# A graph kernel in three passes: z transposed by accumulating transposes, z and y in 2 KB pieces, edge products of pass two in high and low parts

## What was changed

The product with root2 in pass one is made transposed, in one product of 512 columns, and added by VectorE to a transposed copy of x in SBUF (xT, made by ScalarE); z is stored transposed, and pass two loads it in 2 KB pieces and adds it with four accumulating transposes. The high part of xT is now made by GpSimd, and the sums of pass one take windows and one-hot matrix as they are in float32. y is stored in 2 KB pieces, its rows in another order, and rows_of_y computes the places at which pass three gathers them; pass three stores its output in pieces of 512 bytes. The edge products of pass two go over high and low parts. Windows of pass two are loaded three steps ahead, with a lag of 9.

```diff
+    def place(self):
+
         return self.i * (UNROLL * self.size) + self.size * self.c
...
-        z_tab = nc.dram_tensor("z_tab", (N, D), F32).ap()
-        y_tab = nc.dram_tensor("y_tab", (N, D), F32).ap()
+
+        z_tab = nc.dram_tensor("z_tab", (NODE_GROUPS * NODES, D), F32).ap()
+
+        y_tab = nc.dram_tensor("y_tab", (NODE_GROUPS * NODES, D), F32).ap()
...
-        onehot_r = edgeT_lo[:, :, :].rearrange("p k (u q) -> p k u q", u=U)
-        window_hi, window_lo = [t[:, :, :].rearrange("p k (u f) -> p k u f", u=U) for t in (aggT_hi, aggT_lo)]
-        node_hid = sb("node_hid", [P, 2, 2, NODES])
+        xT = node_hid[:, :, :, :].rearrange("p k m n -> p (k m) n")
...
+        def in_order(t):
+
+            return t.rearrange("p t (j u) -> p u (t j)", u=U)
...
+                        pool.wait_ge(s_xT, n.done(1))
                         pool.wait_ge(s_win[n.slot(4)], n.landed(16 * U, 4))
                         pool.tensor_tensor(rel_all[:, bass.ds(n.number * U, U)], window1[:, n.slot(4), :, DEST],
                                            starts[:, bass.ds(n.number * U, U)], ALU.subtract)
-                        pool.tensor_copy(inv_all[:, bass.ds(n.number * U, U)], window1[:, n.slot(4), :, INV])
-                        pool.tensor_copy(window_hi[:, n.slot(2), :, :], window1[:, n.slot(4), :, 0:D]).then_inc(s_dr, 1)
+                        pool.tensor_copy(inv_all[:, bass.ds(n.number * U, U)], window1[:, n.slot(4), :, INV]).then_inc(s_dr, 1)
+                        pool.tensor_copy(nodeT_hi[:, n.slot(2), :], xT[:, n.slot(4), :]).then_inc(s_hi, 1)
...
-                            pe.wait_ge(s_lo, n.back(1).done(1))
+                            pe.wait_ge(s_xT, n.back(1).done(1))
...
-                            pe.matmul(spread(sums, t), window_hi[:, n1.slot(2), t, :], onehot_r[:, n1.slot(2), t, :], start=False, stop=False)
-                            mm = pe.matmul(spread(sums, t), window_lo[:, n1.slot(2), t, :], onehot_r[:, n1.slot(2), t, :],
+                            mm = pe.matmul(spread(sums, t), window1[:, n1.slot(4), t, 0:D], onehot[:, n1.slot(2), t, :],
...
-                        for u in range(U):
-                            mm = pe.matmul(tiles(bank[7])[:, u, :], x1T[:, n2.slot(2), u * P:(u + 1) * P], r2[:, :], start=True, stop=True)
-                        mm.then_inc(s_r2, 1)
+                        pe.matmul(bank[7][:, :], r2[:, :], x1T[:, n2.slot(2), :], start=True, stop=True).then_inc(s_r2, 1)
...
-                        if n.follows(2):
-                            act.wait_ge(s_ag, n.back(2).done(1))
+                        if n.follows(4):
+                            act.wait_ge(s_z, n.back(4).done(1))
                         act.wait_ge(s_T, n.done(1))
-                        act.activation(nodeT_hi[:, n.slot(2), :], bank[3][:, :], ACT.Copy).then_inc(s_hi, 1)
+                        act.activation(xT[:, n.slot(4), :], bank[3][:, :], ACT.Copy).then_inc(s_xT, 1)
...
-                    store_nodes(act, n.back(4), z_tab, four_nodes, z, s_z, s_pz)
+                    store_nodes(act, n.back(4), z_tab, four_nodes, z, s_z, s_pz, placed=True)
...
+                        rows_of_y(dve)
...
-                        dve.tensor_tensor(z[:, n3.slot(4), :, :], tiles(bank[7]), node_in[:, n3.slot(8), :, :], ALU.add).then_inc(s_z, 1)
+                        dve.tensor_tensor(in_order(z[:, n3.slot(4), :, :]), tiles(bank[7]),
+                                          xT[:, n3.slot(4), :].rearrange("p (u j) -> p u j", u=U), ALU.add).then_inc(s_z, 1)
...
-                        make_onehot(dve, n, node_iota_u, s_ag, onehot_r)
-                        dve.tensor_tensor(window_lo[:, n.slot(2), :, :], window1[:, n.slot(4), :, 0:D], window_hi[:, n.slot(2), :, :],
-                                          ALU.subtract).then_inc(s_oh, 1)
+                        make_onehot(dve, n, node_iota_u, s_ag, onehot).then_inc(s_oh, 1)
                         dve.wait_ge(s_hi, n.done(1))
-                        dve.tensor_tensor(nodeT_lo[:, n.slot(2), :], bank[3][:, :], nodeT_hi[:, n.slot(2), :], ALU.subtract).then_inc(s_lo, 1)
+                        dve.tensor_tensor(nodeT_lo[:, n.slot(2), :], xT[:, n.slot(4), :], nodeT_hi[:, n.slot(2), :], ALU.subtract).then_inc(s_lo, 1)
...
-            e = ConvEdges("conv2", x1_tab, w2, messages[1], mess)
+            e = ConvEdges("conv2", x1_tab, w2, messages[1], mess, w2_hi, w2_lo)
...
-            LAG = 8
+            LAG = 9
...
-                    e.store(sp, g.back(3))
-                    load_windows(sp, n.back(-2), messages[1], window, s_win, s_ag, e.s_put if joined else None)
+                    load_windows(sp, n.back(-3), messages[1], window, s_win, s_ag, e.s_put if joined else None)
+                    e.store(sp, g.back(2))
...
-                        pe.matmul(sums[:, :], ident[:, :], node_in[:, n.slot(8), :, :].rearrange("p u f -> p (u f)"),
-                                  start=False, stop=False)
+                        for u in range(U):
+                            pe.matmul(tiles(sums)[:, u, :], node_in[:, n.slot(8), u, :], ident[:, :], start=False, stop=False, is_transpose=True)
...
-                    load_nodes(act, n.back(-3), z_tab, tile_nodes, s_x, s_ag)
-                    store_nodes(act, n.back(4), y_tab, tile_nodes, done, norm.s_y, s_put)
+                    load_nodes(act, n.back(-3), z_tab, four_nodes, s_x, s_ag, placed=True)
+                    store_nodes(act, n.back(4), y_tab, four_nodes, done, norm.s_y, s_put, placed=True)
...
+                    e.low_T(dve, g)
...
-                    load_nodes(sp, n.back(-3), y_tab, four_nodes, s_x, s_T)
+                    load_nodes(sp, n.back(-3), y_tab, four_nodes, s_x, s_T, placed=True)
...
-                    store_nodes(sp, n.back(5), out, four_nodes, done, norm.s_y, s_put)
+                    store_nodes(sp, n.back(5), out, tile_nodes, done, norm.s_y, s_put)
...
+                    fetch_sources(pool, g.back(-1), s_idx, s_eT, src_y)
...
-                            mm = pe.matmul(spread(bank[4], t), window[:, n.slot(4), t, :], onehot[:, n.slot(2), t, :], start=True, stop=True)
+                            mm = pe.matmul(tiles(bank[4])[:, t, :], window[:, n.slot(4), t, :], onehot[:, n.slot(2), t, :], start=True, stop=True)
...
-                        make_weighted_onehot(dve, n, node_iota_u, s_oh, s_ag)
+                        make_weighted_onehot(dve, n, node_iota, s_oh, s_ag)
...
+                act.activation(w2_hi[:, :, :], w2[:, :, :], ACT.Copy)
...
+        def rows_of_y(dve):
+
+            every = slice(None), slice(None), slice(None)
+            dve.tensor_scalar(src_row[every], src_all[every], FULL * NODES, FULL * NODES - FIRST_LAST, ALU.is_ge, ALU.mult).then_inc(s_b2, 1)
+            dve.wait_ge(s_b2, 6)
+            dve.tensor_tensor(src_row[every], src_row[every], src_all[every], ALU.add).then_inc(s_b2, 1)
+            dve.wait_ge(s_b2, 7)
+            dve.tensor_scalar(src_tile[every], src_row[every], 7, U - 1, ALU.logical_shift_right, ALU.bitwise_and).then_inc(s_b2, 1)
+            dve.tensor_scalar(src_y[every], src_row[every], P - 1, 2, ALU.bitwise_and, ALU.logical_shift_left).then_inc(s_b2, 1)
+            dve.wait_ge(s_b2, 9)
+            dve.tensor_tensor(src_y[every], src_y[every], src_tile[every], ALU.bitwise_or).then_inc(s_b2, 1)
+            dve.tensor_scalar(src_row[every], src_row[every], -NODES, None, ALU.bitwise_and).then_inc(s_b2, 1)
+            dve.wait_ge(s_b2, 11)
+            dve.tensor_tensor(src_y[every], src_y[every], src_row[every], ALU.bitwise_or).then_inc(s_y_rows, 1)
...
+            dve.tensor_tensor(w2_lo[:, :, :], w2[:, :, :], w2_hi[:, :, :], ALU.subtract)
```

More of the change, by code:

```diff
@@ L78, in base @@
         return self.i * (UNROLL * self.size) + self.size * self.c
+    def place(self):
+        return self.i * (UNROLL * self.size) + self.size * self.c
 def build(nc, x, src, dst, edge_attr, edge_weight, W1, root1, b1, W2, root2, b2,
@@ L178, in build @@
         src_all = sb("src_all", [P, G + 1, V], I32)
+        src_y = sb("src_y", [P, G + 1, V], I32)
+        src_tile = sb("src_tile", [P, G + 1, V], I32)
+        src_row = sb("src_row", [P, G + 1, V], I32)
         u_all = sb("u_all", [P, G, V])
@@ L196, in build @@
         w1_hi, w1_lo = sb("w1_hi", [P, 2, D], F32R), sb("w1_lo", [P, 2, D], F32R)
+        w2_hi, w2_lo = sb("w2_hi", [P, 2, D], F32R), sb("w2_lo", [P, 2, D], F32R)
         r1_hi, r1_lo = sb("r1_hi", [P, D], F32R), sb("r1_lo", [P, D], F32R)
@@ L230, in build @@
         x1T = sb("x1T", [P, 2, NODES])
+        node_hid = sb("node_hid", [P, 2, 2, NODES])
         rowsT_hi, rowsT_lo = edgeT_hi[:, :, 0:EDGES], edgeT_hi[:, :, EDGES:2 * EDGES]
-        onehot_r = edgeT_lo[:, :, :].rearrange("p k (u q) -> p k u q", u=U)
-        window_hi, window_lo = [t[:, :, :].rearrange("p k (u f) -> p k u f", u=U) for t in (aggT_hi, aggT_lo)]
-        node_hid = sb("node_hid", [P, 2, 2, NODES])
```

(30 more changed lines are left out.)

## What the kernel has to compute

```python
def spline_conv(x, src, dst, u, W, root, bias):
    h = jnp.einsum('nd,kdo->kno', x, W)
    msg = (1.0 - u)[:, None] * h[0][src] + u[:, None] * h[1][src]
    agg = jax.ops.segment_sum(msg, dst, num_segments=n)
    agg = agg / jnp.maximum(cnt, 1.0)[:, None]
    return agg + x @ root + bias
...
x1 = spline_conv(x, src, dst, u, W1, root1, b1)
x2 = spline_conv(x1, src, dst, u, W2, root2, b2)
y = _layernorm(x + x2)
h = concatenate([y[src], edge_attr]); h = relu(h @ W1a + b1a) @ W1b + b1b
agg = segment_mean(h, dst)
h2 = concatenate([y, agg, u_glob])
out = _layernorm(y + relu(h2 @ W2a + b2a) @ W2b + b2b)
```

## Baseline

| | |
|---|---|
| time, median of 3 | 1750.63 us (1747.11 to 1753.85) |
| the profiled execution | 1747.66 us, span 1745.5 us |
| busy share, TensorE / its weight loads | 92% / 83% |
| busy share, VectorE / ScalarE / GpSimd | 68% / 59% / 51% |
| moved in all | 350.59 MB, mean 201 GB/s |

### Its profile

How to read it: one execution, slowest core, us unless ns; L and a number is a source line. 1 busy time by engine, 2 the same in 40 slices (tenths; PEclk the granted TensorE clock), 3 DMA queues, 4 the chain that set the end, 5 groups by cost and what they waited for, 6 DMA issues and landing times. The chain is left out here.

```text
span 1745.5 us, 45395 instructions
## 1 busy us (share of the span) xinstructions
PE 1610.5 (92%) x11379; PEld 1454.5 (83%) x11406; DVE 1180.2 (68%) x3980; ACT 1030.9 (59%) x2556; POOL 894.8 (51%) x1295
## 2 busy tenths in 40 slices
PE   2799999999959898998589999999999999999997
PEld 1699999999947676766389999999999999999986
DVE  3788888888727687878546666666666666666665
ACT  0466666666527676777545666666666666666655
POOL 4587777778368666663074443333333333333211
PEclk9899999999969999999899999999999999999999
DMA  2599999999859999999754444444444444444431
GB/s 74 140 305 296 310 309 309 307 305 312 288 163 279 293 292 292 311 305 291 210 173 126 139 134 141 135 137 135 135 135 135 135 135 135 135 136 138 129 114 61
DMA packets 422667, 350.59 MB, mean 201 GB/s; under 512 B 46544, under 2 KB 350354, under 8 KB 422578
## 3 DMA queue, kind: packets, MB, share of 16 engines
q1 hardware_dynamic: 268738, 206.70, 39.0%
q10 hardware_dynamic: 135024, 104.30, 18.4%
q0 software_dynamic: 18816, 38.57, 8.1%
HBM read 207.83 MB, written 141.56 MB: 200 GB/s over the span
## 5 line engine op out<-in xcount | busy, mean ns | idle before, releaser
L915 POOL TENSOR_TENSOR node_in<-node_in,b2b_bc 128x512 f32<-128x512 f32 x98 | 126.4, 1290 | 468.1 <-PE banks L946 468.0
L370 POOL DMA_INDIRECT erows<-x_tab,src_now x196 | 202.8, 1035 | 74.6 <-issue 45.2
L370 POOL DMA_INDIRECT erows<-in_x_dram,src_now x196 | 206.4, 1053 | 50.7 <-issue 45.2
L503 ACT ACTIVATE std<-mv,eps 128x4 f32<-128x4 f32 x196 | 58.1, 297 | 289.6 <-DVE mv L494 198.9
L370 POOL DMA_INDIRECT erows<-y_tab,src_now x196 | 199.6, 1018 | 47.1 <-issue 45.5
L334 ACT ACTIVATE part<-banks,omu_mean 128x128 f32<-128x128 f32 x392 | 122.5, 363 | 162.1 <-PE banks L304 104.6
L1065 DVE TENSOR_TENSOR aggT_lo<-banks,aggT_hi 128x512 fp32r<-128x512 f32 x98 | 67.8, 692 | 148.8 <-ACT aggT_hi L1025 148.8
L1049 DVE TENSOR_TENSOR edgeT_lo<-banks,edgeT_hi 128x512 fp32r<-128x512 f32 x98 | 67.8, 692 | 139.8 <-ACT edgeT_hi L1008 139.8
L523 ACT ACTIVATE done<-val,nmr,rstd 128x128 f32<-128x128 f32 x392 | 161.0, 491 | 0.0
L346 DVE SCALAR_TENSOR_TENSOR mess<-banks,u_mean,part 128x128 f32<-128x128 f32 x392 | 118.8, 344 | 56.2 <-ACT part L334 55.2
L994 PE MATMUL banks<-w2b,node_hid 128*128 128x128 f32 x784 | 151.4, 275 | 1.0 <-DVE val L1061 1.0
(11 more groups left out here) (185 smaller groups left out, 5004.8 us busy)
## 6 DMA issues: line engine op xcount, KB each, us to landing
window<-messages SPq DMA_DIRECT2D x784, 64.0 KB
window<-messages SPq DMA_DIRECT2D x392, 65.0 KB
node_in<-in_x_dram SPq DMA_DIRECT2D x98, 256.0 KB, 4.2
x_tab<-val ACTq DMA_DIRECT2D x98, 256.0 KB
z_tab<-done ACTq DMA_DIRECT2D x98, 256.0 KB
node_in<-z_tab ACTq DMA_DIRECT2D x98, 256.0 KB
y_tab<-done ACTq DMA_DIRECT2D x98, 256.0 KB
node_in<-y_tab SPq DMA_DIRECT2D x98, 256.0 KB, 2.6
```

What stands on the lines that cost most here:

```text
L370: pool.indirect_dma_start(erows[:, g.slot(8), v, :], None, table, IndirectOffsetOnAxis(ap=src_now[:, g.slot(8), v:v + 1], axis=0), bounds_ ...
L915: pool.tensor_tensor(node_in[:, n.slot(8), :, :], node_in[:, n.slot(8), :, :], b2b_bc[:, :].unsqueeze(1).to_broadcast([P, U, D]), ALU.add) ...
```

## On the chip

New time over old: 1.0165, so slower.

The kernel after the change takes 1781.86 us (median of 4 runs, 1777.83 to 1785.98), the one before 1752.24 us beside it: ratio 1.0165, 95% interval [1.0119, 1.0211]. It is slower, by 30 us, where 17 us less were forecast. Its profiled execution took 1783.12 us, with a span of 1781.2 us.

A forecast was written before the change was run, and what follows sets the result against it. Pass one was taken as bound by TensorE with no gain, pass two by the DMA engines, then VectorE: 20 us saved there, about 3 given back, so 17 us less, 1733 us, range 1714 to 1752.

The forecast's parts named there:

- Pass two is bound by the DMA engines; at the price of 2 KB pieces they would allow 3.15 us a group, and VectorE 3.3.: Pass two: DMA share 1.01 at 3.51 us a group; at 43.1 us per MB DMA allows 3.15, VectorE with gaps 3.3.
- VectorE takes over at 3.3 us a group, and 20 us are saved.: Pass two: VectorE becomes the bound at about 3.3 us; a group saves 0.2 us, over 98 groups 20 us.
- the added subtraction: Pass two: VectorE gains the low part of the gathered rows, 0.42 us a group, on top of 2.74 us.
- Pass one is bound by TensorE; no gain.: Pass one: TensorE busy 359 of 360 us; four float32 products take about as long as the eight old ones, no gain.
- The rival that I had named: Pass one: high copy of x on GpSimd waits for ScalarE's copy; part of the way to slower, chance of slower 0.09.
- The way to the other side that I had named: GpSimd's copy and pass two's tighter waits through VectorE; 0.15 us more per pass-one group, pass two no gain: 1765 us; slower 0.09.
- The start gives back about 3 us.: One more step of lag, the row arithmetic and one more weight split cost about 3 us of the gain.

## Afterwards

### Why the prediction was wrong

**Main cause, shown for pass two.** After the change pass two is paced by SyncE, the engine that issues the DMAs of windows and messages, and not by an engine of the busy table. Its own instructions took 3.37 us of a group there, as they had before, when a group took 3.47 us. The change took work off TensorE and the DMA engines and none off SyncE, so it had at most 0.1 us a group to give; and it lengthened what SyncE waits for. Stores of messages in pass two landed in 4.16 us on average instead of 3.42, and in 21 of 52 turns instead of 9 of 56 that was later than SyncE came to wait for them; the waits rose from 0.09 to 0.39 us a group, and pass two from 338.7 to 359.4 us. With the store put ahead of the window loads, so that two turns lie between, pass two took 330.3 us and the whole 1762.4; with the message stores of both passes issued by ScalarE, passes one and two took 418.0 and 309.3 us and the whole 1720.3 instead of 1781.9.

**"Pass two is bound by the DMA engines; at the price of 2 KB pieces they would allow 3.15 us a group, and VectorE 3.3." The step that failed.** The prediction counted three engines and put SyncE's instructions and its waits at nothing. They took 3.37 us and then 0.39: more than either bound. After the change the DMA share fell to 0.91 to 0.92 while the group got longer, 3.76 us, so the DMA engines were not the bound any more. Before it, their share was 1.01 and SyncE's own work lay 0.1 us under the period; which of the two held the pass isn't shown, as no run takes work off SyncE in the kernel before. The size was off too: 2 KB pieces cost 49.0 us per MB in pass two, not the 43.1 of pass one; most pieces take 84 ns, as there, but the mean is 99.

**"VectorE takes over at 3.3 us a group, and 20 us are saved." Right for the engines, wrong for the kernel.** With the message stores off SyncE a group took 3.20 us, VectorE was busy 186 of 200 us and the DMA share was 1.01. The sums for the engines held once the queue that feeds them was out of the way; the transposes saved TensorE 0.4 us a group where 0.5 was forecast, the added subtraction measured 413 ns against 424, and undoing it alone gained nothing (1781.2 us).

**"Pass one is bound by TensorE; no gain." Right on work, wrong on the pass.** The group stayed at 4.29 us where nothing stalled. But 13.5 us of stalls came, mostly where the loop turns, and pass one took 430.1 us instead of 419.1. With message stores issued by ScalarE the stalls were 0.9 us. That fits SyncE's full stream, 4.42 of 4.47 us a group, but does not show it: three kernels that leave SyncE's stream and pass one's code as they are (float32 products; pieces, products and lag undone; transposes undone) had stalls of 0.6 to 1.3 us in their traces as well. The rival that I had named, the high copy of x on GpSimd, gave back 3.5 us of pass one when it was undone, with the stalls kept, and kernels with one and the same pass one differ by more. The way to the other side that I had named, with 0.15 us more a group in pass one and no gain in pass two, would have given 1765 us; it left out the 21 us that pass two lost.

**"The start gives back about 3 us."** It was 2.3 us at the start and 2.2 at the border of the passes.

**What stays open.** First, why the landing grew. Undoing the 2 KB pieces alone brought it to 3.88 us with a whole of 1778.7; undoing the float32r products or the third step of window loads alone left it at 4.10 and 4.21. Undoing the transposes of z alone took pass two to 346.5 us at a landing of 4.00, so shorter work on TensorE goes with costlier waits of SyncE in a way that I haven't shown. Second, pass one after the change took 416 to 418 us in some kernels and 425 to 432 in others with the same code for it; the kernel with float32 edge products in pass two had runs from 1763.6 to 1790.0 us. There SyncE's own work was 4.24 us in a group of 4.28, which leaves little to win back a lost turn, and with the message stores on ScalarE four runs lay within 3.1 us. That fits, but what decides between the two wasn't tried.

### What to carry to other kernels

Count the issuing queue as an engine: sum the instructions of SyncE per group, register loads included, and compare that with the period, above all where the DMA share is near 1 and many transfers are small. Where a queue both stores something and waits for its landing, put enough turns between the two, or give the store to another queue; here that one move turned a loss of 1.7% into a gain of 1.9%. Here a change that relieved busy engines showed nothing until the queue had slack.

### What the runs showed of the hardware

Issuing one DMA from SyncE took 0.33 us, 0.5 us with the address arithmetic and moves before it; in pass one after the change one in ten took over 0.7 us, and the longest 2.5 us. The load of 16 registers took 1.0 to 2.9 us. Three records of SyncE from pass one after the change (start, length, instruction, line; rows between them left out):

```
358.16 0.86 Sync DMA_DIRECT2D 431 window<-messages
361.43 0.33 Sync DMA_DIRECT2D 449 node_in<-in_x_dram
361.92 2.76 Sync TENSOR_LOAD 421 <-start_row
```

The Trainium skill, DMA: Bandwidth & Descriptors, section "Issuing engines are not separate DMA queues", says that issuing from several engines saves only the sequencer's time, "which is usually small relative to the DMA itself". The traces agree: with the message stores on ScalarE the windows of pass two landed 4.4 us after their issue, not sooner than before that move (4.1), and an issue of 0.5 us is small beside that. But SyncE was full, and the 0.7 us a group taken off it in pass two, with the like in pass one, went with 62 us of the whole.

VectorE's one-hot with both inputs in SBUF took 0.97 us while GpSimd copied and 0.69 us without that. The Trainium skill, SBUF — State Buffer, section "Who interferes with whom", says that a VectorE instruction with two SBUF inputs contends with a GpSimd instruction that reads SBUF; the trace agrees.

A stall of TensorE can cost more than its length. After 3.19 us idle in pass two, the eight passes over windows took 1.71 us instead of 1.05, on TensorE in order of time:

```profile
757.75 0.38 PE L815 MATMUL banks<-b_rows,ones 128*128 128x512 bf16 x1 [3.19 <-DMA window<-messages]
757.96 0.60 PE L818 MATMUL banks<-ident,node_in 128*128 128x128 f32 x4
758.39 1.71 PE L820 MATMUL banks<-window,onehot 128*128 128x128 f32 x8
```

The mean granted clock from 758 to 762 us was 0.58, so for most of it the lower of the two levels, 1.2 GHz of 2.4; from 763 to 767 us it was 1.00. Over 600:800 the mean was 0.95 after the change and 1.00 with the message stores on ScalarE.
